# A decoder layer on one core: runs of four key tiles, the first batch's keys inside self-attention, a transposed feed-forward, and a square root one step earlier

## The chip, the cores and the metric

The kernel runs on one core of one Trainium2 chip. The metric is device time in microseconds (us). A measurement of the kernel before and of the kernel after is taken on the same chip, several executions each.

## The reference

One pre-norm decoder layer on x of 32 batches x 56 tokens x 128 features, in float32. Each of the three parts adds to its own input after a layer norm without weights.

```
x = x + self_attention(layernorm(x))      # one head of 64, causal
x = x + cross_attention(layernorm(x), ctx, mask)
                                          # 16 heads of 8, 1500 context rows per batch;
                                          # softmax(Q K^T / sqrt(8)), masked keys -1e9
x = x + feed_forward(layernorm(x))
# feed_forward(x): W -> ternary(W) = sign(W) * min(round(|W| / mean|W|), 1)
#   h = gelu(x @ ternary(W_fc).T)                 # 512 features, exact Gelu
#   h = (h - mean) * rsqrt(var + 1e-5) * ln_w + ln_b
#   y = h @ ternary(W_proj).T
```

## The kernel before, in words

Each engine has its own program, in one function (`block.sync`, `block.gpsimd`, `block.scalar`, `block.tensor`, `block.vector`), and an engine works through it strictly in order. Semaphores tie the five orders together: `wait_ge(sem, n)` holds an engine's queue, `then_inc` counts up. No planner and no priorities: the written order is the order.

The tokens of two batches, 112 rows, make one pair; there are 16 pairs, in four quads of four.

**Start.** Self-attention takes two halves of two quads. TensorE turns the normed tokens, projects queries, keys and values, makes the score products, turns the probabilities, applies the values and the output weights; ScalarE copies out of PSUM and takes the exponentials; VectorE copies, adds the causal mask, norms and adds the residual. Eight PSUM banks (`bank1`) serve the two quads of a half, four each. Then `queries_half(0)` projects the cross-attention queries of the first half, and `queries_half(1)` stands in the first step below (`FIRST`, tile 7).

**Cross-attention** goes by steps, one per batch, and two more ahead of batch 0 (`steps[0]` is `FIRST`, b = -2; `steps[1]`, b = -1). A step has 12 tiles of 125 keys. In tile t TensorE runs

* the score tile S (L820): eight products, one for each pair of heads, into one of two pairs of banks of `psS`; the stationary operand is `stack`, which holds the keys as bf16 high and low part, the mask rows and a shift row,
* a piece for a coming batch into one of the two banks of `psA` (`piece`, L719 to L743): turning the context (T, batch b+2), projecting its keys (K, batch b+2) or its values (V, batch b+1),
* at some tiles a run of probability-times-value tiles W (L757): each tile is eight float32 matmuls whose outputs lie in the four 32-column quarters of the array, four side by side.

The places are `TURNED, KEYED, VALUED = {0: 0, 1: 1, 3: 2}, {4: 0, 5: 1, 6: 2}, {7: 0, 8: 1, 9: 2}`. A run has three tiles and comes behind tiles 4, 7, 10 and tile 1 of the next step. ScalarE takes the exponential of each S (L556) into one of six buffers `probs`; S of tile t waits for the exponential of tile t-2. ScalarE also copies the turned context (L564) and rounds the keys to the high part (L571). VectorE makes the low part (L1258) and its maximum (L1144), copies the values (L1270), divides (L1177 to L1185), makes the mask rows and a flag "some key is valid" (`mask_of`, L1205 to L1217) behind the last value copy, and the queries (`queries`, L1224 to L1237) after TensorE has broadcast the flag (L845, tile 2). `judged` (L1159) decides whether the coming batch needs a maximum ahead of its softmax.

SP issues all transfers: per step the context of batch b+3, the stack rows of b+1, the mask, a store of the queries and, when that has landed, their load in stacked form, and the store of the keys of b+2, in this order. GpSimd copies the mask rows into the stack (L477).

Steps b = -2 to 1 and the last four are written out; those between are a loop over pairs of steps. In `steps[2]` and `steps[3]` the ternary weights are made. In `LAST` (b = 31) the variance, the square root (`std(5)`, L488) and the norm ahead of the feed-forward stand at tiles 2, 3, 5 and 9.

**Feed-forward.** `hidden(n)` (L884): tokens on the partitions, 512 features along the row, one product per pair; Gelu (L579) into `hid`; VectorE takes the statistics (L1322), norms (L1339); TensorE turns each pair's 512 features back onto the partitions (L899), ScalarE multiplies by the weight and adds the bias of the layer norm out of PSUM into `hT` (L592, four instructions per pair), TensorE projects (L910), VectorE adds to x (L1351) and SP stores by quads.

## Time and profile before

| what | us |
|---|---|
| median of 3 runs | 755.53 (754.22 to 756.14) |
| profiled execution | 758.77 |
| its span, first to last instruction | 756.8 |
| first score tile of batch 0 | 91.23 |
| feed-forward's first product | 703.92 |
| TensorE matmuls busy | 680.9 (90%) |
| VectorE / ScalarE / GpSimd busy | 504.6 / 503.5 / 214.2 |

The span is cut into the start (to 91), the 32 steps of cross-attention (to 704) and the feed-forward. The times in the rows below count from the span's start. A row of the timeline gives start, duration, engine, line of the kernel, operation, what it writes and reads, the shape and how many instructions are merged; float32 products pass the array twice, and each pass counts as one. In square brackets stands the engine's idle time ahead of the row and what ended it. The end of a matmul is modelled, so the time that a group takes on TensorE is read from its start to the next group's start.

### The profile page before, as it was taken

To read this page: it belongs to the slowest core of one execution; us is meant where nothing else is said; L and a number is where in the kernel's file an instruction comes from. 1 tells how busy PE (TensorE), PEld (TensorE's weight loads), DVE (VectorE), ACT (ScalarE), POOL (GpSimd) and SP (SyncE) were. 2 spreads that over 40 slices of the span, in tenths; PEclk is the share of its full clock that TensorE was granted. 3 is DMA by queue.
4 is the path that set the end of the run, shared out by engine and by line. 5 is a ranking of instruction groups with operands and counts; after the bars stand their busy time and mean duration, and the time that the engine had idled before them with its cause. 6 is when DMAs were issued, how large, how long until landed. Compare 5 with 4: busy or idle time off the path is not lost.

```text
span 756.8 us, 28380 instructions
## 1 busy us (share of the span) xinstructions
PE 680.9 (90%) x11182; PEld 531.3 (70%) x11183; DVE 504.6 (67%) x1257; ACT 503.5 (67%) x734; POOL 214.2 (28%) x280
## 2 busy tenths in 40 slices
PE   3886699989999999999999999999999999987877
PEld 1663477767777777777777777777777777776456
DVE  6677677646766666666666666666666666664653
ACT  1343457757777777777777777777777777657687
POOL 4111333333333333333333333333333333230000
PEclk9876899999999999999999999999999999999989
DMA  7102877867888888888888888888888888660001
GB/s 160 43 0 82 203 185 186 189 153 175 185 192 193 191 192 190 193 191 194 191 193 192 192 192 192 192 192 192 192 192 192 192 192 193 154 137 9 1 13 36
DMA packets 106725, 119.81 MB, mean 158 GB/s; under 512 B 31264, under 2 KB 84288, under 8 KB 106688
## 3 DMA queue, kind: packets, MB, share of 16 engines
q1 hardware_dynamic: 106688, 119.29, 67.8%
q8 instruction: 26, 0.43, 0.3%
q14 instruction: 11, 0.09, 0.0%
HBM read 90.11 MB, written 29.16 MB: 158 GB/s over the span
## 4 chain that ended last, share of the span: by engine, by line
PE 59%; ACT 16%; DVE 13%; issue 8%; POOL 1%; DMA 1%; ACTq 1%; DVEq 0%; SPq 0%; POOLq 0%
PE psV L757 17%; PE psS L820 15%; PE psA L743 12%; ACT probs L556 7%; DVE rec L1180 3%; DVE khl L1258 3%; PE psA L719 3%; ACT khl L571 3%; DVE kmax L1144 2%; ACT ctxT L564 2%; ACT stack L592 2%; PE psA L728 1%; PE psM L774 1%; PE psS L884 1%; PE psS L910 1%
## 5 line engine op out<-in xcount | busy, mean ns | idle before, releaser
L556 ACT ACTIVATE probs<-psS 125x896 f32<-125x896 f32 x384 | 347.7, 921 | 179.4 <-PE psS L820 177.9
L477 POOL COPY stack<-mb 57x750 int32<-57x750 int32 x256 | 197.3, 826 | 408.8 <-PE psS L820 220.6
L820 PEld LDWEIGHTS psS<-qs,stack 121*128 121x128 bf16 x3072 | 168.9, 98 | 93.4 <-issue 57.7
L820 PE MATMUL psS<-qs,stack 121*128 121x112 bf16 x3072 | 210.2, 214 | 25.2 <-ACT probs L556 16.8
L757 PE MATMUL psV<-probs,vt 125*32 125x112 f32 x6144 | 174.7, 262 | 0.2 <-ACT probs L556 0.2
L757 PEld LDWEIGHTS psV<-probs,vt 125*32 125x32 f32 x6144 | 143.4, 110 | 34.8 <-ACT probs L556 27.1
L1258 DVE SCALAR_TENSOR_TENSOR khl<-psA,bk_c,khl 128x500 bf16<-128x500 f32 x96 | 70.1, 730 | 70.2 <-ACT khl L571 70.1
L743 PE MATMUL psA<-wvT,ctxT 128*125 128x128 f32 x768 | 106.7, 282 | 9.2 <-DVE khl L1258 8.8
L728 PE MATMUL psA<-ctxT,wkT 128*128 128x500 f32 x192 | 103.4, 622 | 3.7 <-issue 1.9
L743 PEld LDWEIGHTS psA<-wvT,ctxT 128*125 128x125 f32 x768 | 91.3, 188 | 14.9 <-DVE khl L1258 14.3
L1270 DVE COPY vt<-psA 125x512 f32<-125x512 f32 x96 | 66.1, 688 | 24.8 <-PE psA L743 23.2
L571 ACT ACTIVATE khl<-psA,bk_c 128x500 bf16<-128x500 f32 x96 | 65.8, 685 | 6.7 <-PE psA L728 6.7
L1144 DVE TENSOR_REDUCE kmax<-khl 128x1 f32<-128x500 bf16 x96 | 63.3, 660 | 0.0
L1167 DVE TENSOR_SCALAR even<-psV,head_of 128x112 f32<-128x112 f32 x32 | 10.7, 334 | 74.0 <-PE psV L757 74.0
L719 PE MATMUL psA<-ident,cin 125*128 125x125 f32 x384 | 59.0, 279 | 0.2 <-ACT ctxT L564 0.2
L1205 DVE TENSOR_SCALAR_CACHE_REDUCE m<-mask_in 57x1500 bf16<-57x1500 int32 x32 | 54.8, 1712 | 4.1 <-issue 3.4
L564 ACT COPY ctxT<-psA 128x500 f32<-128x500 f32 x96 | 56.0, 585 | 1.0 <-PE psA L719 1.0
L719 PEld LDWEIGHTS psA<-ident,cin 125*128 125x128 f32 x384 | 41.3, 144 | 1.5 <-issue 0.9
L728 PEld LDWEIGHTS psA<-ctxT,wkT 128*128 128x128 f32 x192 | 29.6, 194 | 7.1 <-issue 5.9
L1180 DVE RECIPROCAL rec<-den 128x112 f32<-128x112 f32 x32 | 27.3, 853 | 1.1
L592 ACT ACTIVATE stack<-psA,lnb_c,lnw_c 128x112 f32<-128x112 f32 x64 | 22.4, 448 | 1.7 <-PE psA L899 1.7
L910 PE MATMUL psS<-wprT,stack 128*112 128x128 f32 x128 | 17.9, 283 | 4.2 <-ACT stack L592 4.2
(188 smaller groups left out, 492.5 us busy)
## 6 DMA issues: line engine op xcount, KB each, us to landing
stack<-khl_scratch SPq DMA_DIRECT2D x64, 750.0 KB, 8.5
khl_scratch<-khl SPq DMA_DIRECT2D x32, 750.0 KB, 3.8
cin<-in_ctx_dram SPq DMA_DIRECT2D x32, 672.0 KB
mask_in<-in_mask_BxSxS_ik_dram SPq DMA_DIRECT2D x32, 281.2 KB
qhl_scratch<-qhl SPq DMA_DIRECT2D x32, 112.0 KB, 6.7
qs<-qhl_scratch SPq DMA_DIRECT2D x64, 56.0 KB, 2.0
cin<-in_ctx_dram SPq DMA_DIRECT2D x32, 78.0 KB
mask_in<-in_mask_BxSxS_ik_dram SPq DMA_DIRECT2D x32, 46.9 KB
```

The source lines that it names most:

```text
L477: nc.gpsimd.tensor_copy(stack[CROW:ROWS, s.par(1), g * S2:(g + 1) * S2].bitcast(I32), mb[CROW:ROWS, :].bitcast(I32)).then_inc(rep_done, 1)
L556: nc.scalar.activation(probs[:, t % 6, :].rearrange("p (h n) -> p h n", h=2), psS[0:KP, 2 * (t % 2):2 * (t % 2) + 2, 0:G * GQ // 2], ACT.E ...
L564: nc.scalar.copy(ctxT[:, s.u, j * JW:(j + 1) * JW], psA[:, j % 2, 0:JW]).then_inc(ctxT_ev, 1)
L571: nc.scalar.activation(khl[:, 0, j * JW:(j + 1) * JW], psA[:, (j + 1) % 2, 0:JW], ACT.Identity, bias=bk_c[:, :]).then_inc(khi_ev, 1)
L719: last = nc.tensor.transpose(psA[:, j % 2, n * KP:(n + 1) * KP], cin[:, s.u, TPB * j + n, :], ident[0:KP, 0:KP])
L728: nc.tensor.matmul(psA[:, (j + 1) % 2, 0:JW], wkT[:, :], ctxT[:, s.u, j * JW:(j + 1) * JW], start=True, stop=True).then_inc(kp_done, 1)
L743: last = nc.tensor.matmul(psA[0:KP, j % 2, n * D:(n + 1) * D], ctxT[:, s.par(1), k0:k0 + KP], wvT[:, :], start=True, stop=True)
L757: last = nc.tensor.matmul(psV[32 * j:32 * j + 32, a * GQ:(a + 1) * GQ], vt[:, s.par(k), t, g, :], probs[:, t % 6, g * GQ:(g + 1) * GQ], st ...
L820: last = nc.tensor.matmul(psS[:, 2 * (t % 2) + g // 4, (g % 4) * GQ:(g % 4 + 1) * GQ], keys_of(s.u, g, t), qs[0:ROWS, s.u, g, :], start=Tr ...
L1144: nc.vector.tensor_reduce(kmax[:, j:j + 1], khl[:, 0, j * JW:(j + 1) * JW], AX.X, ALU.max, apply_absolute_value=True).then_inc(kmax_c, 1)
L1258: nc.vector.scalar_tensor_tensor(khl[:, 1, j * JW:(j + 1) * JW], psA[:, (j + 1) % 2, 0:JW], bk_c[:, :], khl[:, 0, j * JW:(j + 1) * JW], AL ...
L1270: nc.vector.tensor_copy(vt[:, s.par(1), TPB * j:TPB * (j + 1), :, 0:GR].rearrange("p t g r -> p (t g) r"), psA[0:KP, j % 2, :].rearrange(" ...
```

## The change

* **Runs of four, pieces apart.** W runs have four tiles, behind tiles 5, 9 and tile 1 of the next step. The pieces stand at tiles 0, 2, 3 (T), 4, 6, 7 (K) and 8, 10, 11 (V); the bank of `psA` now alternates over the nine pieces of a step. The context copies stand at tiles 1, 2, 3 on ScalarE. Judging moves from tile 8 to 9. A step's first S waits for two of the three value copies; the third is waited for ahead of T1 and of the first W. On SP's queue the store of the queries stands ahead of the mask load.
* **First batch's keys.** The contexts of batches 0 and 1 are loaded behind the weights, ahead of the biases. T, K and the low parts of batch 0 are put into the two halves of self-attention on TensorE, ScalarE and VectorE; `bank1` gives up two banks. The weight sums and the first mask work move there too. `FIRST` keeps only the bookkeeping; `queries_half(1)` moves to tile 10 of `steps[1]`, and its square root (`std(4)`) to tile 0. In `steps[1]` the second stack load stands behind the query store. GpSimd copies the first mask rows ahead of the last two bias additions.
* **Feed-forward transposed.** The hidden features lie on the partitions from the start: four products of 448 token columns per quad. Gelu writes `hT`, ScalarE squares it, VectorE sums the four chunks of squares. The projection gets one column of ones more (the sum of the hidden values), and one-column products give the sum of squares. The layer norm's weight goes into the projection weights; the mean's and the bias's parts are two rows, made in `LAST` by eight products with ones. GpSimd adds the bias row to x; the end is y + (-mean) * row, then times the reciprocal deviation, plus x, in three groups of pairs (6, 6, 4).
* **Square root.** `std(5)` moves from tile 3 of `LAST` to tile 10 of the step before, its variance from tile 2 to tile 8.

```
-        TURNED, KEYED, VALUED = {0: 0, 1: 1, 3: 2}, {4: 0, 5: 1, 6: 2}, {7: 0, 8: 1, 9: 2}
+        TURNED, KEYED, VALUED = {0: 0, 2: 1, 3: 2}, {4: 0, 6: 1, 7: 2}, {8: 0, 10: 1, 11: 2}
+        COPIED = {1: (0,), 2: (1,), 3: (2,)}
+        def bank_of(s, piece):
+            return psA[:, (s.u + piece) % 2, :]
...
+            load_ctx(0, 0)
+            load_ctx(1, 1)
             sp.dma_start(bq_c[:, :], bq.rearrange("(p o) -> p o", o=1)).then_inc(b_ld, 16)
...
                 if half == 0:
+                    context_copied(0)
+                    context_copied(1)
                     std(2, NP // 2, NP)
...
+                if half == 0:
+                    context_copied(2)
+                    keys_high(0)
+                else:
+                    std(3, 0, NP // 2)
+                    keys_high(1)
...
+                if half == 0:
+                    context_turned(2)
+                    keys_projected(0)
+                else:
+                    keys_projected(1)
+                    keys_projected(2)
                 for u in range(2):
                     pe.wait_ge(p1_ready, 2 * half + u + 1)
...
                     variance(0, NP // 2, D)
+                    mask_of(steps[1])
...
                     normed(2 * (1 - half) + u, u, xn_ready)
+                if half == 0:
+                    keys_low(0)
+                    weight_sums()
+                else:
+                    keys_low(1)
+                    keys_low(2)
...
             def weigh_run(s, k, t):
 
-                for n in range(3):
+                for n in range(4):
                     weigh(s, k, t + n)
...
-                    pe.wait_ge(v_ev, NJ * (b + 1))
+                    if s is steps[2]:
+                        pe.wait_ge(qT_ready, NQ)
+
+                    pe.wait_ge(v_ev, NJ * b + 2)
...
                     if t == 1 and s.has(-1):
-                        weigh_run(s, -1, KT - 3)
-                    elif t > 1 and t % 3 == 1 and s.has(0):
-                        weigh_run(s, 0, t - 4)
+                        weigh_run(s, -1, KT - 4)
+                    elif t > 1 and t % 4 == 1 and s.has(0):
+                        weigh_run(s, 0, t - 5)
...
-                    if s is FIRST and t == 7:
+                    if s is steps[1] and t == 10:
                         queries_half(1)
...
-                    if s is LAST and t == 3:
+                    if s is steps[-2] and t == 10:
 
                         std(5, 0, NP - 1)
...
+            def hidden(n):
+                for c in range(FC):
+                    m = FC * n + c
+                    act.wait_ge(f_fc, m + 1)
+                    if n >= 2 and c == 0:
+                        act.wait_ge(f_y, n - 1)
+                    nc.scalar.activation(hT[n % 2][:, c, :], psS[:, m % 2, 0:QT], ACT.Gelu).then_inc(f_gelu, 1)
+                    if c:
+                        squared(m - 1)
+                squared(FC * n + FC - 1)
...
             hidden(0)
             project_out(end)
             ffn_tokens(2)
             hidden(1)
+            projected(0)
             hidden(2)
             ffn_tokens(3)
+            projected(1)
             hidden(3)
+            projected(2)
+            projected(3)
```

## Rows read from the trace of the kernel before

**Rows 1.** Windows: busy time of each engine in 38 us, granted clock, DMA
```profile
300.10:338.10 38.00, 36.42 (x670) 29.07 (x670) 26.03 (x63) 27.25 (x37) 12.32 (x18) 1.00 0.82 191
```
**Rows 2.** The chain of waits in order of time: start, us, what
```profile
300.14 1.14 PE psA L743 x8
...
338.17 1.14 PE psA L743 x8
```
**Rows 3.** The timeline of TensorE in two steps
```profile
304.99 1.10 PE L743 MATMUL psA<-wvT,ctxT 128*125 128x128 f32 x8
305.92 0.56 PE L820 MATMUL psS<-qs,stack 121*128 121x112 bf16 x8
...
308.50 0.60 PE L719 MATMUL psA<-ident,cin 125*128 125x125 f32 x4
309.28 0.57 PE L820 MATMUL psS<-qs,stack 121*128 121x112 bf16 x8 [0.18 <-ACT probs L556]
...
312.33 0.60 PE L719 MATMUL psA<-ident,cin 125*128 125x125 f32 x4
313.16 0.57 PE L820 MATMUL psS<-qs,stack 121*128 121x112 bf16 x8 [0.23 <-ACT probs L556]
...
317.55 1.06 PE L728 MATMUL psA<-ctxT,wkT 128*128 128x500 f32 x2
318.45 0.56 PE L820 MATMUL psS<-qs,stack 121*128 121x112 bf16 x8
319.25 1.14 PE L743 MATMUL psA<-wvT,ctxT 128*125 128x128 f32 x8 [0.23 <-DVE khl L1258]
...
327.26 0.56 PE L820 MATMUL psS<-qs,stack 121*128 121x112 bf16 x8 [0.41 <-issue]
327.66 0.60 PE L719 MATMUL psA<-ident,cin 125*128 125x125 f32 x4
328.10 0.26 PE L820 MATMUL psS<-qs,stack 121*128 121x112 bf16 x2
```
**Rows 4.** The timeline of TensorE, narrow windows at both ends of one run
```profile
301.21 0.30 PE L757 MATMUL psV<-probs,vt 125*32 125x112 f32 x4
...
302.29 0.28 PE L757 MATMUL psV<-probs,vt 125*32 125x112 f32 x4
302.50 0.69 PE L774 MATMUL psM<-woT,oT 128*112 128x128 f32 x4
```
**Rows 5.** The timeline of ScalarE and VectorE in the same two steps
```profile
306.52 0.92 ACT L556 ACTIVATE probs<-psS 125x896 f32<-125x896 f32 x1 [0.41 <-PE psS L820]
...
308.85 0.25 DVE L1213 TENSOR_SCALAR some_d<-ident,some 57x56 bf16<-57x56 f32 x1
...
315.80 0.74 DVE L1258 SCALAR_TENSOR_TENSOR khl<-psA,bk_c,khl 128x500 bf16<-128x500 f32 x1 [2.15 <-ACT khl L571]
...
318.46 0.73 DVE L1258 SCALAR_TENSOR_TENSOR khl<-psA,bk_c,khl 128x500 bf16<-128x500 f32 x1
```
**Rows 6.** The page's DMA issues: what, count, size, median us to landing
```profile
stack<-khl_scratch SPq DMA_DIRECT2D x64, 750.0 KB, 8.5
```
**Rows 7.** The timeline from the last step to the end
```profile
694.15 0.57 PE L820 MATMUL psS<-qs,stack 121*128 121x112 bf16 x8 [2.00 <-ACT probs L556]
...
703.92 3.69 PE L884 MATMUL psS<-wfcT,xnT_b 128*112 128x512 f32 x8
...
719.75 2.06 ACT L579 ACTIVATE stack<-psS 112x512 f32<-112x512 f32 x4
...
753.60 0.29 DVE L1351 TENSOR_TENSOR xs<-psS,xs 112x128 f32<-112x128 f32 x1 [1.05 <-PE psS L910]
```
**Rows 8.** The timeline of the start and of batch 0
```profile
62.22 1.18 PE L719 MATMUL psA<-ident,cin 125*128 125x125 f32 x8
...
69.44 0.67 DVE L1144 TENSOR_REDUCE kmax<-khl 128x1 f32<-128x500 bf16 x1
...
95.31 0.38 PE L854 MATMUL psM<-wsum,ones 128*128 128x2 f32 x2 [2.25 <-DVE wsum L1101]
```

More of the change, by code:

```diff
@@ L387, in step @@
                         sp.sem_inc(shift_ld, 16)
-                if s.has(3):
+                if s.has(3) and s is not FIRST:
                     at_least(sp, tr_done, tr_free)
@@ L601, in _ @@
+            hidden(0)
+            ffn_tokens(2)
+            hidden(1)
+            std(6, NP - 1, NP)
+            hidden(2)
+            ffn_tokens(3)
+            hidden(3)
+            for n, (c0, c1, _) in enumerate(GROUPS):
+                std(7 + n, c0, c1)
         @block.tensor
@@ L708, in piece @@
                 b = s.b
-                if t in TURNED and s.has(2):
+                if t in TURNED and s.has(2) and s is not FIRST:
                     j = TURNED[t]
@@ L823, in step @@
                     piece(s, t)
+                    if s is steps[1] and t == 5:
+                        pe.wait_ge(qe_ready, 1)
+                        pe.wait_ge(qk_ready, 1)
+                        nc.tensor.matmul(psM[0:1, 0:H], qk_max[:, :], head_cols[:, :], start=True,
+                                         stop=True).then_inc(bound_done, 1)
                     if t == FLAG_AT and s.has(1):
@@ L856, in step @@
                         ternary(s)
+                    if s is LAST and t == 1:
+                        pe.wait_ge(x3_ready, s.i)
+                        pe.wait_ge(calm_ready, b + 1)
+                        pe.wait_ge(nmax_ready, b + 1)
+                        for a, rows in enumerate((wprX[:, :, 0:D], tmp_t[:, :].rearrange("p (c d) -> p c d", d=D))):
+                            for c in range(FC):
+                                last = nc.tensor.matmul(psM[0:TOK, a * D:(a + 1) * D], ones[:, 0:TOK], rows[:, c, :],
+                                                        start=(c == 0), stop=(c == FC - 1))
+                        last.then_inc(rows_done, 1)
                     if s is LAST and t == KT - 2:
@@ L859, in step @@
                             ffn_tokens(n)
-                    if t == 8 and s.has(2):
+                    if t == 9 and s.has(2) and s is not FIRST:
                         if s in WEIGHT_STEPS:
@@ L1120, in ternary_used @@
                 dve.wait_ge(tern_tr, n + 2)
[L1121 to L1122 removed]
+                if n == 0:
+                    last = nc.vector.tensor_copy(wfcT[:, :], psM[:, :])
+                else:
+                    for c in range(FC):
+                        part = psM[:, c * D:(c + 1) * D]
+                        nc.vector.tensor_scalar(tmp_t[:, c * D:(c + 1) * D], part, lnb_c[:, c:c + 1], None, ALU.mult)
+                        last = nc.vector.tensor_scalar(wprX[:, c, 0:D], part, lnw_c[:, c:c + 1], None, ALU.mult)
+                last.then_inc(tern_ev, 1)
             def maxima(s):
@@ L1276, in step @@
                         residual(s)
-                    if t == 8 and s.has(2):
+                    if s is steps[1] and t == 5:
+                        judged(FIRST)
+                    if t == 9 and s.has(2) and s is not FIRST:
                         judged(s)
@@ L1326, in _, with added @@
+            def added(n, c0, c1, quads):
+                deviation(7 + n, c0, c1)
+                dve.wait_ge(f_half, n + 1)
+                dve.wait_ge(rows_added, quads)
+                for m in range(c0, c1):
+                    nc.vector.scalar_tensor_tensor(xs[:, m, :], half_y[:, m, :], rstd[:, m:m + 1], xs[:, m, :],
+                                                   ALU.mult, ALU.add).then_inc(f_out, 1)
             ffn_tokens(2)
```

447 lines of the change are left out of this document (256 added, 191 removed).

## The prediction

> **What bounds the kernel now.** I read the windows first. In 38 us of the loop TensorE's matmuls are busy 36.42 us, ScalarE 27.25, VectorE 26.03, the DMA engines 0.82 of the time, and the granted clock is 1.00 [rows 1]: the loop is a queue of matmuls. Second the chain of waits in order of time: the first value piece stands at 300.14 and again at 338.17, two batches later [rows 2], so a batch takes (338.17 - 300.14) / 2 = 19.01 us. Third, TensorE's timeline of such a pair [rows 3]: what is not work there is what a reorder can remove. From start to next start an undisturbed score tile S takes 0.40 us (327.26 to 327.66), a turning piece T 0.44 (327.66 to 328.10), a key piece K 0.90 (317.55 to 318.45), a value piece V 0.93 (304.99 to 305.92). Against that stand: T then S 0.78 (308.50 to 309.28, an exponential is late), T then S 0.83 (312.33 to 313.16, the same), S then V 0.80 (318.45 to 319.25, the low part of the keys on VectorE is late).
>
> **Loop, waits.** Three stalls: T at tile 0, 0.78 - 0.44 = 0.34 in one batch of two (in the other, S at 327.26 comes after an issue gap of 0.41, the loop's back edge, which stays). T at tile 3: 0.83 - 0.44 = 0.39. Tile 7, S to V0: 0.80 - 0.40 = 0.40. Together 0.17 + 0.39 + 0.40 = 0.96 us a batch. Do they go? I walk the new order S0 T0, S1 W(8-11 of the batch before), S2 T1, S3 T2, S4 K0, S5 W(0-3), S6 K1, S7 K2, S8 V0, S9 W(4-7), S10 V1, S11 V2 (W is a run), with S0 at 0. An exponential starts 0.60 after its S (305.92 to 306.52) and takes 0.92 [rows 3, 5], so S(t+2) may start some 1.57 after S(t). The first W starts at 1.3 and ends at 3.0; S2 3.0, S3 3.9, S4 4.7 (exponential 2 ready at 4.6), K0, S5 6.05 (exponential 3 ready at 5.9), W to 8.2, S6 8.2, K1, S7 9.5, K2, S8 10.8, V0 11.2, S9 12.2, W to 14.4, S10 and V1 15.8, S11 and V2, next S0 17.2. V0 needs the low part of keys 1. VectorE makes that of keys 0 from 7.8 on and gets to the next 2.66 later (315.80 to 318.46, it divides in between [rows 5]): ready 11.3, so the stall of 0.40 shrinks to 0.1. **What is late next** is the broadcast matmul at tile 2. It waits for a flag that VectorE makes behind the copy of V2. V2 now stands at tile 11, not 9; from its start the flag needs 4.1 us (304.99 to 308.85 + 0.25 [rows 3, 5]) and has 4.8. Behind the waiting matmul stand S3 and all that follows, and ScalarE waits for those. The slack is 0.7; as long as it holds, the move costs nothing, and any overshoot is paid in each batch. Judging moves from tile 8 to 9, ahead of the copy of V1 on VectorE: it ends at about 15.0, V1 is ready at 16.0. S0 waits for two value copies, not three. On SP's queue the query store moves ahead of the mask load, so that only the stack rows (8.5 us to landing [rows 6]) are ahead of it; the key store behind it is due at 12.6, and the queue is through by 11.
>
> **Loop, runs.** A run of three tiles is 12 groups of four side-by-side matmuls: first group 301.21, twelfth 302.29, so 0.098 a group; but the next instruction starts at 302.50, 0.21 after the twelfth [rows 4]. Leaving a run thus costs 0.11, entering is estimated at as much: 0.22 a run. Four runs become three: 0.22 a batch. The Trainium skill ("TensorEngine Tiling (Array Packing)", Key Properties) says that changing the tiling mode drains TensorE; the gap of 0.11 agrees. If that drain were all that the reorder saves, the loop would gain 0.22, which is a rival below.
>
> The stalls and the run give 0.96 - 0.10 + 0.22 = 1.08. The walk gives 17.2 for a batch without output projection; with 0.5 for that and 0.57 for the back edge, each in one batch of two, 17.7, a gain of 1.3. I take 1.25, nearer the walk, which counts every item; bounds 0.6 (the flag 0.5 late) and 1.4. For 28 batches 35 us (17 to 39).
>
> **Start.** Off the path goes the stretch from the first turning piece of batch 0 at 62.22 to its last key maximum at 69.44 + 0.67 = 70.11 [rows 8]: 7.9 us. Its matmuls fill gaps of the softmax. Onto VectorE inside self-attention come three low key parts with maxima (0.74 + 0.67 each [rows 5, 8], 4.2), two weight sums (within the 2.25 that TensorE waits for them at 95.31 [rows 8], estimated 1.4) and the first mask work (most of the 4.1 above, estimated 2.8): 8.4. The first key part, the sums and the mask, 5.6, delay the second half, whose score products wait for copies queued behind the mask work. The loads of two contexts now stand ahead of the bias loads on SP's queue; GpSimd's bias additions and the keys need those half a stage later, 0 to 1. The second query half moves behind the second batch's keys: its normings now stand on VectorE ahead of the value copies, 2 to 4. In exchange S0 skips the third value copy, and the key store and the stack load start earlier, 2 to 4. I take -2, bounds -9 (all added work hidden) and +4 (none of it, and nothing in exchange). Batch 0: the wait of 2.25 at 95.31 goes, -2.3; the sums then lie under self-attention and are counted there. The folding of the layer norm's weight and bias into the projection adds eight small VectorE operations once, ahead of one judgement: +0.5 (0 to 2).
>
> **Square root.** At 694.15 S waits 2.00 us for ScalarE, which switches tables twice [rows 7]. A step earlier this lies behind a run and two value pieces, which hide half: -1. LAST also gets eight products of 128 columns, sums over the projection's rows, ahead of S2: 1.8 by V's spacing, while ScalarE idles. With the 2.00 gone and 1 + 1.8 come, the net is 0 to -1 if half of the sums hide behind exponentials; I take -0.7 (-3 to +2). The Trainium skill ("ScalarE: Activation LUTs", What ACT_TABLE_LOAD costs) gives about 2.66 us with the drain for each switch. The wait of 2.00 for a pair does not bear that out; by that figure the step would save an estimated 3 us more.
>
> **Feed-forward.** Now: from 703.92 to the last addition at 753.60 + 0.29 [rows 7], 50.0 us, then the last store. It is a chain: each of 16 token pairs passes TensorE (transposes), ScalarE (scalings) and TensorE again. New, for four pairs: four hidden products of 448 columns, 0.8 each on TensorE (K's 0.90 for 500, scaled), but ScalarE does a Gelu and a Square for each, 0.46 apiece (four of 512 columns in 2.06 [rows 7], scaled): 0.92, so 3.7 in all. Then 16 accumulating products of 129 columns, 0.95 a pair (V's 0.93 for eight passes of 128), 3.8, and four one-column sums, 0.4: 4.2. Four times 7.9 = 31.6; token transposes and the output projection 1.6: 33.2. The tables for the one square root inside lie beside the first projection. Tail: variance chain, root, ten scaled additions (0.29 each), 4.2. 37.4 against 50.0: -12.6. Bounds -16 (Squares off the path) and -6 (products a fifth slower).
>
> **Sum.** -35.0 - 2.0 - 2.3 + 0.5 - 0.7 - 12.6 = -52.1. The profiled execution took 758.77 us (756.8 span, 2.0 around it) and would take 706.7; the runs' median is 755.53, 3.2 lower. I set the difference against that: 755.5 - 52.1 = **703 us**.
>
> **Rivals.**
> Half the loop's gain: flag or low keys are late and take 0.6 of the 1.25 us: 703 + 17 = 720. For it: K1, K2, V0 still follow one another, with slacks of 0.7 and none. Against it: VectorE idles 30% of a step [rows 1].
> Only the drain counts: exponentials and keys hold up other places, 0.22 x 28 = 6 instead of 35: 732. This is also how it comes out if the change doesn't do what it says, since T2, K0 still have neighbours on both sides and the pieces are not truly at each other tile. The walk speaks against it.
> The feed-forward gains nothing: if Square needs another table than Gelu, 32 switches of 1.0 us (half of 2.00) are 32 us on ScalarE, of which the projections cover some 12: 703 + 20 = 723. No Square stands in the rows; copies load no table beside either function.
> Slower: transfers set the step, at S0's wait for the stack rows. 0.82 x 19.0 = 15.6 us of transfers [rows 1] must fit into 17.8. If the denser step stretched them, each batch would take their time; with 17 us gained outside the loop, it decides above 19.6 us a batch, and at 20 the time is 755.5 - 17 + 28 = 767. Against it: the stack rows have a whole step for their 8.5 us.
>
> **How the numbers follow.** Forecast 0.63 (own range 692 to 714), half the gain 0.18, drain only 0.08, feed-forward 0.04, drain and feed-forward together 0.02 (752; I count it as no change, that is within 0.3%, about what a measurement here can tell), transfers 0.05. The range takes in the bounds and the second case: 689 to 726. Faster 0.93, same 0.02, slower 0.05.
>
> **What would show it.** The same piece two batches apart at 35.5 us, not 38.0; no wait over 0.3 at S1, S4, V0; a run of four in 1.68. First S0 between 82 and 95. Feed-forward 34 to 44 us with no table loads between Gelus. Wrong if a batch takes over 18.4, if the broadcast or S0's stack wait shows in each step, or if the first S0 comes later than 95.

## The result and the profile after

The changed kernel takes 684.03 us (median of 4 runs, 682.93 to 689.17) against 755.7 for the kernel before in the same session: a ratio of 0.907, with 95% interval 0.902 to 0.912. The forecast was 703 and its range began at 689: faster, as predicted, but by some 72 us instead of 52.

The profiled execution took 684.77 us with a span of 682.7 (758.77 and 756.8 before), 74.0 less. Cut at three points that both traces have, the first score tile of batch 0, the first feed-forward product and the end of the last addition:

| stretch | before | after | change | predicted |
|---|---|---|---|---|
| start, to the first score tile | 91.23 | 80.10 | -11.1 | -2 |
| 32 batches, to the feed-forward | 612.69 | 563.00 | -49.7 | -37.5 |
| feed-forward, to the last addition | 50.0 | 36.7 | -13.2 | -12.6 |

The page of the changed kernel (busy times, and TensorE's granted clock over 40 slices, in tenths):
```profile
PE 637.4 (93%) x11166; PEld 529.6 (78%) x11167; DVE 509.7 (75%) x1275; ACT 487.2 (71%) x687; POOL 219.0 (32%) x285
...
PEclk9988899999999999999999999999999999999999
```
**The loop.** Windows over two steps of the changed kernel (start:end, length, then busy time of PE, PEld, DVE, ACT, POOL, granted clock, DMA share, GB/s), the answer to [rows 1]:
```profile
310.80:345.83 35.03, 34.84 (x672) 29.67 (x670) 26.85 (x62) 27.31 (x37) 12.32 (x16) 1.00 0.90 209
```
35.03 us for two batches are 17.51 each (19.01 before), and TensorE is busy for all but 0.2 of the 35.03. TensorE's timeline of the changed kernel (start, us, line, operation) shows what became of the waits of [rows 2 to 4]:
```profile
312.13 1.74 PE L855 MATMUL psV<-probs,vt 125*32 125x112 f32 x64
313.80 0.57 PE L925 MATMUL psS<-qs,stack 121*128 121x112 bf16 x8
...
321.63 0.56 PE L925 MATMUL psS<-qs,stack 121*128 121x112 bf16 x8
322.14 1.14 PE L840 MATMUL psA<-wvT,ctxT 128*125 128x128 f32 x8
...
327.03 1.10 PE L840 MATMUL psA<-wvT,ctxT 128*125 128x128 f32 x8
327.96 0.56 PE L925 MATMUL psS<-qs,stack 121*128 121x112 bf16 x8
...
337.88 1.06 PE L825 MATMUL psA<-ctxT,wkT 128*128 128x500 f32 x2
339.13 0.69 PE L875 MATMUL psM<-woT,oT 128*112 128x128 f32 x4 [0.18 <-DVE oT L1357]
...
357.16 1.14 PE L840 MATMUL psA<-wvT,ctxT 128*125 128x128 f32 x8
```
The first value piece stands at 322.14 and 357.16: 35.02 for two batches. A run of four takes 1.67 (312.13 to 313.80). Tile 7 waits 0.51 - 0.40 = 0.11 (321.63 to 322.14; 0.40 before). Behind the last value piece the next batch's first score tile follows at once (327.03, 0.93 later 327.96), where [rows 3] had a gap of 0.41. One wait is new: the output projection comes 1.25 after the key piece (337.88 to 339.13), not 0.90; it waits for the division.

**The feed-forward** (ScalarE's timeline of the changed kernel; L652 is Gelu, L642 Square):
```profile
642.55 1.28 ACT L652 ACT_TABLE_LOAD   x1
644.16 0.54 ACT L652 ACTIVATE stack<-psS 128x448 f32<-128x448 f32 x1 [0.33 <-PE psS L1009]
...
645.35 0.57 ACT L642 ACTIVATE stack<-stack 128x448 f32<-128x448 f32 x1
645.82 0.54 ACT L652 ACTIVATE stack<-psS 128x448 f32<-128x448 f32 x1
```
Gelu and Square alternate with no table load between them. From the first product at 643.10 to the end of the last addition (below) are 36.7 us:
```profile
643.10 3.42 PE L1009 MATMUL psS<-xnT_b,wfcT 128*128 128x448 f32 x8
...
678.70 1.14 DVE L1513 SCALAR_TENSOR_TENSOR xs<-probs,rstd,xs 112x128 f32<-112x128 f32 x4
```

### The profile page after: what moved, and what is told of

The parts are those of the page before. It is cut to its first block and busy times, and to the rows that moved or that the text cites. A ratio compares the mean times of both kernels' runs of the same rounds, so it can differ in the third digit from the quotient of the medians.

```text
span 682.7 us, 28306 instructions
## 1 busy us (share of the span) xinstructions
PE 637.4 (93%) x11166; PEld 529.6 (78%) x11167; DVE 509.7 (75%) x1275; ACT 487.2 (71%) x687; POOL 219.0 (32%) x285
## 5 line engine op out<-in xcount | busy, mean ns | idle before, releaser
L619 ACT ACTIVATE probs<-psS 125x896 f32<-125x896 f32 x384 | 351.3, 925 | 127.1 <-PE psS L925 126.9
L517 POOL COPY stack<-mb 57x750 int32<-57x750 int32 x248 | 190.9, 826 | 352.1 <-DVE qhl L1388 352.1
L925 PEld LDWEIGHTS psS<-qs,stack 121*128 121x128 bf16 x3072 | 176.4, 98 | 62.7 <-issue 37.7
L925 PE MATMUL psS<-qs,stack 121*128 121x112 bf16 x3072 | 214.9, 213 | 5.6 <-ACT probs L619 3.6
L855 PE MATMUL psV<-probs,vt 125*32 125x112 f32 x6144 | 167.5, 261 | 2.1 <-issue 1.9
L1422 DVE COPY vt<-psA 125x512 f32<-125x512 f32 x96 | 66.4, 692 | 38.4 <-PE psA L840 38.0
L816 PE MATMUL psA<-ident,cin 125*128 125x125 f32 x372 | 56.4, 275 | 5.7 <-ACT ctxT L627 5.7
L627 ACT COPY ctxT<-psA 128x500 f32<-128x500 f32 x93 | 53.7, 578 | 0.7 <-PE psA L816 0.7
L816 PEld LDWEIGHTS psA<-ident,cin 125*128 125x128 f32 x372 | 39.1, 142 | 6.2 <-ACT ctxT L627 5.8
L1141 DVE TENSOR_SCALAR mb<-m,some 57x1500 bf16<-57x1500 bf16 x32 | 19.6, 613 | 0.0
L1357 DVE TENSOR_TENSOR oT<-own,rec 128x112 f32<-128x112 f32 x32 | 17.3, 541 | 2.3
```

The lines of the kernel that those rows point to most:

```text
L517: nc.gpsimd.tensor_copy(stack[CROW:ROWS, s.par(1), g * S2:(g + 1) * S2].bitcast(I32), mb[CROW:ROWS, :].bitcast(I32)).then_inc(rep_done, 1)
L619: nc.scalar.activation(probs[:, t % 6, :].rearrange("p (h n) -> p h n", h=2), psS[0:KP, 2 * (t % 2):2 * (t % 2) + 2, 0:G * GQ // 2], ACT.E ...
L816: last = nc.tensor.transpose(bank_of(s, j)[:, n * KP:(n + 1) * KP], cin[:, s.u, TPB * j + n, :], ident[0:KP, 0:KP])
L855: last = nc.tensor.matmul(psV[32 * j:32 * j + 32, a * GQ:(a + 1) * GQ], vt[:, s.par(k), t, g, :], probs[:, t % 6, g * GQ:(g + 1) * GQ], st ...
L925: last = nc.tensor.matmul(psS[:, 2 * (t % 2) + g // 4, (g % 4) * GQ:(g % 4 + 1) * GQ], keys_of(s.u, g, t), qs[0:ROWS, s.u, g, :], start=Tr ...
L1422: nc.vector.tensor_copy(vt[:, s.par(1), TPB * j:TPB * (j + 1), :, 0:GR].rearrange("p t g r -> p (t g) r"), bank_of(s, 6 + j)[0:KP, :].rear ...
```

## The experiments

Edits are against the changed kernel. "Step" is the mean distance of first score tiles of neighbouring batches in the undisturbed part of the loop: 17.51 in the changed kernel (17.15 and 17.87 in turn, the longer with the output projection).

### The start: clock or hidden work

**e1_keys_behind.** The first batch's pieces go behind the query half, on three engines.
```diff
-                    context_turned(0)
-                    context_turned(1)
...
             queries_half(0)
+            for j in range(NJ):
+                context_turned(j)
+            for j in range(NJ):
+                keys_projected(j)
```


> The changed kernel, but the first batch's turning and key pieces stand behind the first query half again, on TensorE, ScalarE and VectorE; all else as changed. Theory A (TensorE's clock): in the changed kernel the pieces inside the waits of self-attention keep the granted clock up, so that the products behind them run at the upper level. Without them the first query product comes at 58 to 60 us though VectorE has 4 us less to do ahead of it (it stood at 59.07 before, 55.39 in the changed kernel), the granted clock between 12 and 55 us falls under 0.9, and the first score tile comes at 86 to 92 (80.10 in the changed kernel): 690 to 694 us. Theory B (the pieces were merely hidden, the clock plays no part): the first query product comes at 51 to 55, the first score tile at 83 to 86, the time at 687 to 689.

**e2_keys_behind_filled.** The same, and in the old places transposes that nobody reads.
```diff
+            def filled(runs):
+                for r in range(runs):
+                    for n in range(TPB):
+                        nc.tensor.transpose(psA[:, r % 2, n * KP:(n + 1) * KP], cin[:, 0, TPB * (r % 3) + n, :],
+                                            ident[0:KP, 0:KP])
...
-                    context_turned(0)
-                    context_turned(1)
+                    filled(2)
```


> As the kernel with the first batch's pieces behind the query half, but where TensorE had those pieces inside self-attention it now turns the same context tiles with nobody reading the result (8, 12 and 16 transposes of 125 columns); no other engine does anything for them. Theory A (clock): the first query product comes 3 us or more ahead of the unfilled kernel's, at 52 to 56, with the granted clock back over 0.9 there; the whole kernel is 3 to 5 us under the unfilled one. Theory B: matmuls with no use can only delay; the same as the unfilled kernel or up to 2 us later.

Measured: 693.75 us (ratio 0.919, 0.913 to 0.925) and 697.13 (0.924, 0.919 to 0.929). The windows 25:40 of the four kernels, in the order before, changed, pieces behind, pieces behind with filling; the last three numbers are granted clock, DMA share and GB/s:
```profile
25.00:40.00 15.00, 12.28 (x76) 9.56 (x75) 12.49 (x43) 6.92 (x22) 2.56 (x2) 0.77 0.00 1
```
```profile
25.00:40.00 15.00, 10.83 (x60) 6.87 (x59) 14.02 (x52) 5.53 (x20) 2.57 (x2) 0.81 0.00 1
```
```profile
25.00:40.00 15.00, 12.99 (x65) 11.27 (x65) 13.10 (x45) 4.78 (x19) 3.82 (x3) 0.52 0.01 2
```
```profile
25.00:40.00 15.00, 12.07 (x84) 8.52 (x82) 13.98 (x52) 5.74 (x22) 2.58 (x2) 1.00 0.00 1
```
And TensorE's first query product, then the first score tile, of the kernel with the pieces behind and of the filled one:
```profile
59.72 1.02 PE L691 MATMUL psS<-xnT_b,wqT 128*128 128x448 f32 x2 [0.24 <-ACT xnT_b L559]
...
88.83 0.37 PE L917 MATMUL psS<-qs,stack 121*128 121x112 bf16 x4 [0.52 <-DMA qs<-qhl_scratch]
```
```profile
56.13 1.02 PE L691 MATMUL psS<-xnT_b,wqT 128*128 128x448 f32 x2 [0.24 <-ACT xnT_b L559]
...
87.22 0.39 PE L929 MATMUL psS<-qs,stack 121*128 121x112 bf16 x2
```
The unfilled kernel's clock in this stretch is 0.52, so nearly always the lower level of 1.2 GHz; with matmuls whose result nobody reads it is 1.00, 2.4 GHz throughout, with no other engine's work changed. That much of theory A is shown: both lie outside the 0.68 to 0.89 of the eleven profiles here whose self-attention is the changed kernel's. The kernel with the pieces behind came out as theory A forecast (59.72, 88.83 and 693.75). With filling the first query product comes 3.6 us earlier (56.13). But in those eleven profiles it stands anywhere from 55.39 to 58.73, so one profile of each kernel does not show how much of the 3.6 us the clock is worth. From 40 to 55 us the clock is 0.73 and 0.77, so the gain is not from there. The Trainium skill ("TensorE: Matmul & The Clock Gate", What's actually happening) calls the throttled clock the default and activity what releases it; the pair agrees. But only 1.6 of the 3.6 us reach the first score tile, and the whole kernel gained nothing: its median is 3.4 us higher, where 3 to 5 less was expected, and the two intervals overlap. The other 7.1 us, from 87.22 to 80.10, are real pieces in place of filling: the work that went off the path.

**e7_start_reordered.** Square root behind the context copies, first low key part behind the residual, weight sums later.
```diff
-                    if s is steps[1] and t == 0:
+                    if s is steps[1] and t == 4:
                         std(4, NP // 2, NP)
...
-                    keys_low(0)
-                    weight_sums()
...
                     token_stats(n).then_inc(x2_ready, 1)
+                if half == 0:
+                    keys_low(0)
...
+                    if s is steps[1] and t == 10:
+                        weight_sums()
```


> The changed kernel with three moves in the start: ScalarE takes the square root of the second half's deviations behind the first batch's context copies and first key piece, not ahead of them; VectorE makes the first low key part behind the first half's residual, not ahead of it; VectorE sums the weights' magnitudes in its idle time behind the second value copy. If the reading is right that TensorE's wait of 5.86 us at 57.98 and the wait for the residual at 31.66 to 35.59 stand on the path, the first score tile comes at 74.5 to 77.5 us (80.10 in the changed kernel) and the time is 679 to 682 us. Rival (the first score tile hangs on the query rows, whose loads land at 75.33 and don't move): at 79 to 80, the time 683 to 684.

Measured: 686.38 us (0.909, 0.906 to 0.913), first score tile at 80.09. Taking the waits away gained nothing: the one for the residual went, and its place took another (TensorE's timeline of this kernel):
```profile
40.43 1.00 PE L743 MATMUL psS<-wqkvT,xnT_b 128*112 128x64 f32 x8
44.47 0.71 PE L750 MATMUL psS<-stack 64*112 64x112 f32 x5 [3.04 <-DVE stack L1210]
```
In the changed kernel the same product stands at 43.84. The long wait ahead of the first score tile is there too, now for VectorE's queries (5.79 us up to 67.39). So I read VectorE's queue as the path (93% busy from 25 to 40 in the changed kernel's window above, 14.02 of 15), in which moves gain nothing. The rival is right about the first score tile, within 0.1; the median lies over its 683 to 684, and its reason, the landing of the query rows, is not what these waits show.

### The loop: places, runs and what they cover

**e3_runs_of_three.**
```diff
-                    elif t > 1 and t % 4 == 1 and s.has(0):
-                        weigh_run(s, 0, t - 5)
+                    elif t > 1 and t % 3 == 1 and s.has(0):
+                        weigh_run(s, 0, t - 4)
```


> The changed kernel with four runs of three tiles in a step (at tiles 1, 4, 7 and 10) in place of three runs of four; the pieces stay where the change put them. The drain as I priced it: a fourth run costs 0.2 to 0.25 us a step, 17.51 becomes 17.7 to 17.8, the time 690 to 693 us. Rival (the places of the runs matter through what the exponentials wait for): a step takes 18.2 or more, the time is over 706.

**e10_three_judged_later.** The same with the judging behind the run at tile 10.
```diff
-                    if t == 9 and s.has(2) and s is not FIRST:
+                    if t == 10 and s.has(2) and s is not FIRST:
```


> The changed kernel with four runs of three tiles, as in the kernel with 18.32 us a step, but the judging at tile 10, behind the run there. In that kernel the judging matmul stood bare at tile 9 and waited 0.72 and 0.60 us for VectorE. If that wait is the part of its loss that the drain doesn't explain, a step takes 17.65 to 17.85 us here and the time is 688 to 695 us: the run of four then earned 0.23 us a step by itself, and the rest by covering the judging. Rival (the wait moves to the third value piece or the next step's first copy): 18.1 or more.

Measured: 710.72 us (0.940, 0.934 to 0.946) with a step of 18.32, and 691.61 (0.918, 0.915 to 0.922) with 17.58. TensorE's timeline, first without, then with the judging (L993) moved:
```profile
325.51 0.56 PE L925 MATMUL psS<-qs,stack 121*128 121x112 bf16 x8
326.57 0.20 PE L993 MATMUL psM<-head_cols,qk_max 128*1 128x16 f32 x2 [0.50 <-DVE xs L1366]
```
```profile
310.15 1.36 PE L855 MATMUL psV<-probs,vt 125*32 125x112 f32 x48
311.32 0.21 PE L993 MATMUL psM<-head_cols,qk_max 128*1 128x16 f32 x2
```
Bare behind a score tile the judging waits (1.06 from the tile's start, not 0.40); behind a run it doesn't. So 0.74 of the 0.81 us that e3 loses are the lost cover. Of the drain, 0.24 by the spacings (three runs of 1.67 and four of 1.29, each with 0.09 ahead of it), 0.07 shows in e10: the fourth run at tile 7 stands where the projection's wait of 0.35 in every second step was, and that is 0.17 a step. The two kinds of step show it: without a projection e10 takes 17.39 against 17.16 in the changed kernel, the whole 0.23, with one 17.76 against 17.87.

**e4_old_places.**
```diff
-        TURNED, KEYED, VALUED = {0: 0, 2: 1, 3: 2}, {4: 0, 6: 1, 7: 2}, {8: 0, 10: 1, 11: 2}
+        TURNED, KEYED, VALUED = {0: 0, 1: 1, 3: 2}, {4: 0, 5: 1, 6: 2}, {7: 0, 8: 1, 9: 2}
```


> The changed kernel with the pieces at the tiles of the kernel before (turning 0, 1, 3; keys 4, 5, 6; values 7, 8, 9; the judging at 8 and the context copies with the turning pieces), runs of four kept, and the banks alternating from batch to batch as in the changed kernel. If the places carry the loop's gain, a step takes 18.5 to 18.9 us (19.01 before, 17.51 changed) and the time is 716 to 728 us. Rival (it is the runs of four and the alternating banks that carry it): a step takes 17.6 to 18.0, the time is 687 to 700.

**e11_old_but_last_value.** The old places, but the last value piece at tile 11.
```diff
-        {7: 0, 8: 1, 9: 2}
+        {7: 0, 8: 1, 11: 2}
```


> The kernel with the pieces at the old tiles and runs of four (18.95 us a step), with one piece moved: the third value piece from tile 9 to tile 11, between the last score tile of a step and the first of the next. There the score tile behind 10 and 11 waited 0.78 us in each step, whether the loop's edge lies between or not, so I read it as the exponentials and not as the back edge. If that is so, the wait goes in both steps and a step takes 18.1 to 18.4 us, the time 716 to 728. Rival (the back edge, only every second step): 18.6 to 18.8.

Measured: 742.83 us (0.982, 0.976 to 0.988) with a step of 18.95, and 728.10 (0.965, 0.961 to 0.968) with 18.40. TensorE's timeline at the ends of two neighbouring steps, first all old places (x16 are the score tiles of tiles 10 and 11), then with the piece moved:
```profile
337.43 0.96 PE L925 MATMUL psS<-qs,stack 121*128 121x112 bf16 x16
339.00 0.57 PE L925 MATMUL psS<-qs,stack 121*128 121x112 bf16 x8 [0.62 <-ACT probs L619]
...
355.97 0.96 PE L925 MATMUL psS<-qs,stack 121*128 121x112 bf16 x16
357.54 0.57 PE L925 MATMUL psS<-qs,stack 121*128 121x112 bf16 x8 [0.62 <-ACT probs L619]
```
```profile
335.36 1.10 PE L840 MATMUL psA<-wvT,ctxT 128*125 128x128 f32 x8
336.29 0.56 PE L925 MATMUL psS<-qs,stack 121*128 121x112 bf16 x8
...
353.13 1.10 PE L840 MATMUL psA<-wvT,ctxT 128*125 128x128 f32 x8
354.10 0.56 PE L925 MATMUL psS<-qs,stack 121*128 121x112 bf16 x8
```
The places carry 1.44 of the loop's 1.50 us; without them the runs of four are worth 0.06. e4's step is just over the range expected, and a part of it is its own: three score tiles stand in a row at its step's end (tiles 10, 11 and 0), where the kernel before had a run behind tile 10. That wait is there in both steps, with the loop's edge between them or not, names the exponentials, and goes in both once a value piece stands between (0.93 and 0.97 to the next score tile). e11's 18.40 is at the upper end of its range, its time just over it: with that wait gone, the low keys (0.93 from score tile to value piece, at 328.07) and the judging take part of it back.

**e5_last_value_earlier.**
```diff
-        {8: 0, 10: 1, 11: 2}
+        {8: 0, 9: 1, 10: 2}
```


> The changed kernel with the second and third value piece one tile earlier (tiles 9 and 10, not 10 and 11), so that the last score tile of a step has nothing behind it. Theory A: the loop's back edge, 0.41 to 0.57 us of issue in every second step before, is hidden in the changed kernel by the value piece behind the last score tile; here it is back, a step takes 17.7 to 17.9 us on average (17.51 changed), the time 690 to 696 us. Theory B: the back edge vanished for another cause (the banks that alternate, one value copy less to wait for): a step stays within 0.1 of 17.51, the time within 3 us of 684.

Measured: 694.00 us (0.919, 0.915 to 0.923), step 17.62 (17.54 and 17.69). TensorE's timeline at the step's end:
```profile
334.82 1.10 PE L840 MATMUL psA<-wvT,ctxT 128*125 128x128 f32 x8
335.75 1.05 PE L925 MATMUL psS<-qs,stack 121*128 121x112 bf16 x16
336.64 0.60 PE L816 MATMUL psA<-ident,cin 125*128 125x125 f32 x4
337.32 0.27 PE L925 MATMUL psS<-qs,stack 121*128 121x112 bf16 x2
```
The last score tile and the next batch's first stand side by side (x16 in 0.89); what comes is a wait at the turning piece behind them, 0.68 to the next score tile instead of 0.44: exponentials again. At the other end of the pair of steps it is 0.78 and 0.78 (353.54 to 354.32 to 355.10). So 0.11 is all that can be the edge's, the 0.41 to 0.57 of theory A don't come back, and the step grows by 0.11, near B's bound. Of the 10 us 7.7 lie in the start, where the first score tile comes at 87.83: 3.3 are there by the first query product (58.73), ahead of all that the edit moves, and in the step ahead of batch 0 the third value piece waits 4.30 us for a copy on VectorE (80.53).

**e8_projection_later.**
```diff
-                    if t == 7 and s.u == 0 and s.has(-1):
+                    if t == 8 and s.u == 0 and s.has(-1):
                         project_out(s)
```


> The changed kernel with the output projection and its residual one tile later (tile 8, behind the first value piece). If the 0.34 us that the projection waits for VectorE's division in every second step is what is left of stalls there, the longer of two steps falls from 17.86 to 17.4 to 17.6 us and the time to 678 to 681 us. Rival (the wait moves: the residual is then late for the judging matmul at tile 9): no change within 2 us.

Measured: 692.35 us (0.917, 0.914 to 0.920); the longer step is 18.48 instead of 17.87. The wait didn't go, it split (TensorE's timeline):
```profile
342.94 0.56 PE L925 MATMUL psS<-qs,stack 121*128 121x112 bf16 x8
343.86 1.14 PE L840 MATMUL psA<-wvT,ctxT 128*125 128x128 f32 x8 [0.36 <-DVE khl L1410]
...
347.80 0.20 PE L993 MATMUL psM<-head_cols,qk_max 128*1 128x16 f32 x2 [0.30 <-DVE xs L1366]
```
The low keys are late now, then the residual for the judging. The projection's wait had covered the first. The loss of 8 us is in neither forecast.

**e9_divided_earlier.** So not the waiting matmul is to be moved but what VectorE does ahead of it.
```diff
-                    if t == 4 and s.has(-1):
+                    if t == SOME_AT + 1 and s.has(-1):
                         divided(s)
```


> The changed kernel with VectorE's division by the sums one place earlier: directly behind the query rows (tile 3), where VectorE idles for 1.6 to 2.0 us, and so ahead of the first low key part. Theory A (what is left of stalls in the loop is VectorE's chain behind tile 4: the projection waits 0.35 us for the division in every second step, the first value piece 0.12 for the low keys in the other): both waits go, two steps take 34.5 to 34.7 us (35.03 in the changed kernel), the time 677 to 681 us. Rival (the first low key part is then late and takes the wait over): two steps stay within 0.2 of 35.03.

Measured: 685.38 us (0.908, 0.904 to 0.913). Most pairs of steps take 34.50, as theory A has it, but some steps 17.5 to 18.1 where 17.06 or 17.44 is due, and the median misses its 677 to 681.

### The end, and what a single execution can tell

**e6_root_last.**
```diff
-                    if s is steps[-2] and t == 10:
+                    if s is LAST and t == 3:
                         std(5, 0, NP - 1)
```


> The changed kernel with the last square root and its variance back in the last step (variance at tile 2, root at tile 3). As I priced it the move saves 0.7 us beside the sums over rows, half of the 2.0 us of the two table loads: here the last two steps together take 0 to 2 us longer than in the changed kernel (35.20 us from the first score tile of batch 30 to the feed-forward's start), the time 684 to 686 us. Rival (the last step has no pieces, ScalarE sets its pace, so the loads stand on the path in full and the sums over rows too): 2 to 3 us longer.

Measured: 688.57 us (0.914, 0.909 to 0.918). From batch 30's first score tile to the feed-forward 38.4 us against 35.2; less a stall without visible cause (1.0 here, 2.1 there) 37.4 against 33.1, so 4.3 longer. TensorE's timeline of the last step, then the windows of the wait and of the run behind it:
```profile
634.32 0.93 PE L925 MATMUL psS<-qs,stack 121*128 121x112 bf16 x8 [3.28 <-ACT probs L619]
635.18 3.22 PE L855 MATMUL psV<-probs,vt 125*32 125x112 f32 x64
```
```profile
630.50:635.20 4.70, 1.42 (x20) 1.09 (x20) 4.56 (x15) 4.53 (x5) 1.26 (x1) 0.76 0.00 0
635.20:638.30 3.10, 3.10 (x65) 2.79 (x64) 0.33 (x2) 0.92 (x1) 1.27 (x1) 0.50 0.02 5
```
The table loads cost a wait of 3.28 (it was 2.00 in [rows 7]). TensorE is busy for 1.42 of 4.70 us there, its granted clock falls to 0.50, 1.2 GHz, and the run behind takes 3.22 instead of 1.74: the wait is paid for again. That is more than the rival's 2 to 3.

**e12_three_moves.** The division as above; weight sums in VectorE's wait for the bias loads; the sums over rows in two halves at tiles 3 and 7 of the last step.
```diff
-                    if s is LAST and t == 1:
+                    if s is LAST and t in (3, 7):
...
+            weight_sums()
             dve.wait_ge(b_ld, 16 * N_B)
```


> The changed kernel with three moves: the division directly behind the query rows; the weight sums on VectorE in its wait of 3.1 us for the bias loads at 17.7; in the last step the sums over the projection's rows in two halves, at tiles 3 and 7, where TensorE waits 0.8 us for exponentials, not together at tile 1, where they take 1.84 us on the path. If all three hold: 0.25 us a step (-7), -1.2 in the start, -1.5 in the last step, 673 to 678 us. If the start hangs on other work of VectorE, 676 to 680. If the division's move only shifts the wait, 681 to 684.

Measured: 681.22 us (0.902, 0.898 to 0.906). The last step takes 15.78 us (17.61 in the changed kernel), 1.8 less; the first score tile stands at 79.18, 0.5 to 0.9 earlier. The forecast of 673 to 678 is missed: undisturbed steps take 17.06 and 17.44 us, but several take more, up to 17.92. The interval overlaps that of the changed kernel, so it isn't shown to be faster.

**e13_changed_again** and **e14_divided_again**: the changed kernel and e9, unchanged.

> The changed kernel itself once more. If TensorE's stalls without a visible cause belong to the program (the order and the place of its code), they stand again at 138.9 (1.1 us), 152.2 (0.8) and 614.3 (1.85), within some 0.2 us each, the first score tile comes at 80.1 within 0.5, and the two loop steps take 35.03. If they belong to the execution, they stand elsewhere or have other lengths, and differences of up to 5 us between single profiles of two kernels mean nothing.

> The kernel with the division directly behind the query rows once more. Program: the stall of 4.50 us in batch 30's second run stands again, and steps of 17.8 to 18.1 us, in which the first score tile waits for rows from memory, stand again at batches 14 to 17. Execution: the stall has another length, and the long steps lie elsewhere or are gone, which would make 34.5 us for two steps the rule and the time 677 to 681.

Measured: 686.10 us (0.907, 0.902 to 0.912) and 680.94 (0.905, 0.898 to 0.912). TensorE's timeline in batch 30's second run, first and second profile of the changed kernel:
```profile
616.36 0.40 PE L855 MATMUL psV<-probs,vt 125*32 125x112 f32 x8 [1.85 <-issue]
```
```profile
618.74 0.60 PE L855 MATMUL psV<-probs,vt 125*32 125x112 f32 x8 [4.43 <-issue]
```
The place is the program's, the length the execution's: 1.85 and 4.43 in the same code, and nine of the profiles here have the stall with the same 24 matmuls of the run left, 0.77 to 4.50 long. The gap at 138.9 is gone in the second profile, and that at 152.2 is 0.4 shorter; e9 had 4.50 in batch 30, its repeat none there. The trace gives the stalls no cause, but its packets give one to read. The changed kernel's page lists a queue of its own for instructions:
```profile
q8 instruction: 27, 0.44, 0.3%
```
In the two profiles a packet of 16 KB of this queue ended at 614.71 and 617.24, and the stalls at 616.36 and 618.74, 1.65 and 1.50 later. Of the 39 stalls of 0.25 us and more named "issue" in the changed kernel and its variants, 35 end 1.27 to 1.83 us behind such a packet, and from 160 to 580 us, where the loop's code repeats, the changed kernel has neither. So I read them as TensorE waiting for instructions not yet loaded; no experiment tests it. The steps repeat (17.16 and 17.87 in both profiles), and so does the first score tile (80.10, 79.64).

e9's repeat has no long step. Windows over two steps of its first and second profile:
```profile
328.50:364.31 35.81, 34.83 (x671) 29.73 (x671) 27.84 (x63) 27.31 (x36) 12.34 (x16) 1.00 0.89 204
```
```profile
329.55:364.04 34.49, 34.49 (x672) 29.75 (x671) 27.28 (x62) 27.31 (x37) 12.34 (x16) 1.00 0.92 210
```
In the second TensorE works in all of the 34.49 us. In the first, SyncE issued the loads of the query rows ahead of the score tile at 328.50 only at 325.61, 2.9 us before it; in the changed kernel they go at 322.50, 5.5 before 327.96. They wait for the store of these rows, issued 8.8 us ahead of them in the first profile (316.79 to 325.61) and 6.2 in the second (318.26 to 324.51). The trace names exponentials, but the one that this score tile needs had ended at 326.93, 1.6 us before it. So this long step is a transfer's, and I read the others likewise: the rival in which transfers set the step stands right behind, and at 17.1 to 17.4 us a step an execution can reach it. e12, with the same move, has longer steps too. The move gains 0.26 us a step; over the whole kernel the intervals of e9 and the changed kernel overlap.

## Why the prediction was wrong, point by point

**What bounds the loop** held: a queue of matmuls with stalls that a reorder can remove. The walk's 17.2 us for a batch without output projection came out as 17.16, the run of four as 1.67 (1.68), tile 7's rest as 0.11 (0.1). The broadcast at tile 2, named as late next, doesn't wait (0.44 behind the turning piece, T's own time).

**The loop's term, -35, is the first step that failed.** The steady step gained 1.50, over the bound of 1.4. The sum left 0.57 us in every second step as the loop's back edge "which stays". It went: at the edge the changed kernel's score tile follows the value piece after 0.93 (327.03 to 327.96), the piece's own time. Was the gap the exponentials under the name "issue"? Not by itself: the one that the score tile at 327.26 needs had ended at 326.02, as ScalarE's timeline of the kernel before shows, here with the last score tile of that step:
```profile
325.10 0.92 ACT L556 ACTIVATE probs<-psS 125x896 f32<-125x896 f32 x1 [0.41 <-PE psS L820]
...
326.29 0.57 PE L820 MATMUL psS<-qs,stack 121*128 121x112 bf16 x8
```
But exponentials stand right behind it. From the last score tile to the next batch's second it is 1.81 us there (326.29 to 328.10) and 1.58 in the other step (307.70 to 309.28), which holds the wait of 0.34. So without the gap that wait would have come in its place, and 0.23 of the 0.57 is the edge's own. A value piece between the score tiles covers both; without it e5 waits for exponentials in both steps and has 0.11 at most for the edge. What made the 0.23 stays open. Against the missing 0.28 a step stands 0.17 for the projection's wait, which I didn't see coming. The 29 steps from batch 1 to batch 29 gave 47.3 us: 43.5 from the step, 3.8 from single longer steps before (batches 2, 3 and 28), net of those in the changed kernel. They were not in the sum. One of them is a stall named "issue" (1.91 us up to 160.47), of the kind that e13 shows to differ between executions; whether the others would come again, one profile of the kernel before can't tell.

**Drain.** 0.22 a step for the run saved, 0.24 by the spacings, but as a single edit it is worth 0.06 (e4) or 0.07 (e10): what a run costs and what its neighbours wait can't be added.

**The start, -2, is the second.** It came to -11.1, beyond the bound of -9. In seven profiles of kernels with the changed kernel's start the first score tile stands at 79.64 to 81.47, so it is no single execution's luck. The 7.9 us off the path were right (from the first query product to the first score tile 32.2 became 24.7). Wrong were the 5.6 us of delay in the second half, charged to VectorE's new work. Half of them came: from the turned tokens to the second half's first product it is 3.93 us (31.66 to 35.59, with a wait of 2.87 for VectorE) against 1.23 before (37.24 to 38.47). But the turned tokens stand 5.6 earlier, because the first half's matmuls run faster.

The second quad's products of 448 columns took 1.55 and 1.63 us each before (21.42 to 22.97 to 24.60) and take 0.80 and 0.85 behind the new pieces (19.41 to 20.21 to 21.06). The records give a granted clock of 1.00 there in both kernels; the spacing of 1.5 is what the lower level shows elsewhere (35.59 to 37.11 in the changed kernel, clock 0.50 from 36 to 40), so that part is read from the spacing. Later the records show it, from 50 to 56 us, before and changed:
```profile
50.00:56.00 6.00, 6.00 (x30) 5.43 (x29) 4.14 (x13) 2.26 (x4) 2.52 (x2) 0.50 0.00 0
```
```profile
50.00:56.00 6.00, 5.40 (x44) 4.54 (x43) 5.42 (x13) 4.07 (x8) 2.53 (x2) 1.00 0.00 0
```
From the first product of probabilities and values to the first query product it is 8.49 us before (50.58 to 59.07) and 5.29 changed (50.10 to 55.39). Ahead of it the changed kernel has key pieces (45.98 to 48.09) where TensorE waited 1.91 us for ScalarE before (up to 48.17). I had priced the new pieces as load on a stage and not as what holds its clock up. The granted clock and e2 support this cause; how much of the start it is worth is not shown, since the first query product moves by up to 3.3 us between executions of the same self-attention.

**Batch 0's weight sums**: the step of batch 0 fell by 3.5, of it 2.0 beyond the loop's gain (2.3 predicted); in the repeat it is 19.44, and 0.3 remain. **Square root and row sums**: the last two steps took 34.15 and take 35.20; without the stall of 2.1 that is -1.0, predicted -0.7. Its parts were both too small: the move saves 4.3 (e6), the sums over rows take 1.84 on the path, where half was to hide.

**The feed-forward** came to -13.2 against -12.6: the four hidden products took 3.2 to 3.7 us a block (3.7 predicted), projection and sums 4.3 (4.2), and Square needed no table of its own.

**The rivals.** Half the gain, only the drain, a feed-forward without gain: none came. The slower one, transfers, is near: it showed at 17.1 to 17.4 us a step, just under where this kernel runs, and not above 19.6.

## What to carry to other kernels

Price a reorder by walking the new order tile by tile, and ask of every gap called "issue" which wait stands right behind it and what would cover both. Work moved into an engine's waits is not only hidden: on TensorE it can hold the clock at its upper level for what follows, and a long wait costs a second time in the slower matmuls behind it. A wait is rarely removed by moving who waits (e8): look for the idle time ahead on the engine that is late (e9).

## What the runs showed that was not expected

- Transposes that nobody reads raised the granted clock from 0.52 to 1.00 in 25 to 40 us; the first query product stood 3.6 us earlier, about as much as it moves between executions of one self-attention (55.39 to 58.73).
- After a wait of 3.28 us in the last step the granted clock was 0.50 and a run of four took 3.22 us instead of 1.74.
- Where code runs for the first time TensorE can stall for 0 to 4.5 us, at fixed places with a length that differs between executions of one program, most often 1.3 to 1.8 us behind a 16 KB packet of instructions; so single profiles of two kernels are compared by their steps, not by their spans.
